# The last four half stores issued by SyncE and ScalarE, and a final addition on VectorE instead of GpSimd

## The chip, the cores and the metric

The kernel runs on the 8 cores of one Trainium2 chip. Every core executes the same program on its own share of the sequences, with all the weights. A core has a matrix engine (TensorE, PE), a vector engine (VectorE, DVE), an activation engine (ScalarE, ACT), a general engine (GpSimd, POOL) and a synchronising engine (SyncE, SP) that here only issues transfers. Each engine runs its own list of instructions in order, and semaphores tie the lists together. The metric is the device time of the slowest core in microseconds.

## The reference

The reference embeds tokens, convolves them, and adds an attention and a mixture of experts. Cut to what matters:

```python
h = relu(causal_conv(fake_quant(emb)[tokens], fake_quant(conv)))       # (32, 512, 128)
u = layernorm(h)
h = h + softmax(tanh(u @ W @ u.T)) @ u
u = layernorm(h)                                                       # rows of 128
probs = softmax(u @ gate_w + mean(ins @ rmod_w))                       # 8 experts
combine = top-2 of probs, one_hot times weight
eo = einsum('nl,eld->end', u, expert_w) + expert_b
mod = gam[:, None, None] * eo + bet[:, None, :]
h = h + einsum('ne,end->nd', combine, mod)
```

## The kernel before

32 sequences of 512 tokens are split over 8 cores, so a core has B = 4 sequences, numbered 0 to 3. A sequence is four tiles of 128 tokens by 128 channels (J = 4). What the engines do for one sequence is interleaved with the others in an order that is written out by hand, one list of calls for each engine; there is no scheduler.

At the end of a sequence stands the mixture of experts. For each tile, TensorE computes all eight experts in two PSUM banks of four. VectorE multiplies each of the four even-bank experts by its combine weight and accumulates it into `acc` (`add_expert`, L1327: four instructions a tile). ScalarE scales the four others into `y_odd` (`y_out`, L917). GpSimd sums those four, for two tiles in one go: first two and two into `half_sums` (L1720), then the rest into `odd_sum` (L1726); both are in `add_odd`. Last, GpSimd adds `acc` and `odd_sum` into `out_sb` for the pair of tiles (`finish_on_pool`, L1736) and raises `finished[b][pair]` by two. For tiles 2 and 3 of the last sequence this is done otherwise: TensorE sums `y_odd` in a PSUM bank (`sum_odd`, L645), and VectorE adds bank and `acc` into `out_sb` (`finish_from_bank`, L1334, one tile each). A function `finish`, which does on VectorE what `finish_on_pool` does on GpSimd, is there but nothing calls it.

`out_sb[b]` holds a sequence as 128 partitions by 512 floats: tiles 0 and 1 are the first half, tiles 2 and 3 the second. A token row block of a partition is contiguous in DRAM, so a store of a whole sequence moves 128 rows of 2 KB, and a half store 128 rows of 1 KB. SyncE issues every store. It waits for both pairs of sequences 0, 1 and 2 in turn and stores each whole (L380, 256 KB). Then it waits for the first half of sequence 3, stores it, waits for the second half, and stores it (L385, 128 KB each). At last it waits until all five stores have landed (`out_stored`), which ends the block.

What GpSimd does near the end is set by its list: `finish_on_pool(1, 0, 2)`, `add_odd(3, 0, 2)`, `finish_on_pool(2, 2, 2)`, `finish_on_pool(3, 0, 2)`. The arguments are the sequence, the first tile and the number of tiles. VectorE's list ends with the accumulates of sequence 3, `finish_from_bank(3, 2)` and `finish_from_bank(3, 3)`. ScalarE's ends with `y_out(3, 3)`.

Of the kernel before, what the change touches and what calls it, by code (L numbers as in the profile page):

```python
# [5 lines left out]
def tower_kernel(  # L6
# [32 lines left out]
    B, S = tokens.shape  # L39
# [4 lines left out]
    J = S // P  # L44
# [15 lines left out]
    out_rows = out.rearrange("b (p j) d -> b p j d", j=J)  # L60

    ctx = ExitStack()
    with ctx:
# [3 lines left out]
        def sem(name):  # L67
            return ctx.enter_context(nc.semaphore(name))
# [80 lines left out]
        def sets(name, shape, dt, n=B):  # L149
            return [sb(f"{name}{i}", shape, dt) for i in range(n)]  # L150
# [54 lines left out]
        out_sb = sets("out_sb", [P, J, D], fp32)  # L205
# [27 lines left out]
        out_stored = sem("out_stored")  # L233
# [100 lines left out]
        finished = [[sem(f"finished{b}_{pair}") for pair in range(J // 2)] for b in range(B)]  # L334
# [28 lines left out]
        @block.sync  # L363
        def _(sp):
            sp.dma_start(emb[0:112, :], emb_weight[0:112, :]).then_inc(loaded["emb"], 16)
            sp.dma_start(emb[112:V, :], emb_weight[112:V, :]).then_inc(loaded["emb"], 16)
            sp.dma_start(attn_w[:, :], attn_weight).then_inc(loaded["attn"], 16)
            sp.dma_start(gate_w[:, :], gate_weight).then_inc(loaded["gate"], 16)
            sp.dma_start(ins_w[:, :], instructions[0, :, :]).then_inc(loaded["small"], 16)
            sp.dma_start(gamma_w[:, :], gamma_weight).then_inc(loaded["small"], 16)  # L370
            sp.dma_start(rmod_w[:, :], rmod_weight).then_inc(loaded["small"], 16)
            sp.dma_start(expert_b[:, :], expert_bias).then_inc(loaded["bias"], 16)
            sp.dma_start(expert_w[:, :, :], expert_weight.rearrange("e l d -> l e d")).then_inc(loaded["expert"], 16)
            sp.dma_start(beta_w[:, :, :], beta_weight.rearrange("e h d -> h e d")).then_inc(loaded["beta"], 16)

            for b in range(B - 1):

                for pair in range(J // 2):
                    sp.wait_ge(finished[b][pair], 2)
                sp.dma_start(out_rows[b, :, :, :], out_sb[b][:, :, :]).then_inc(out_stored, 16)  # L380
            for half in range(2):

                js = slice(half * J // 2, (half + 1) * J // 2)
                sp.wait_ge(finished[B - 1][half], 2)
                sp.dma_start(out_rows[B - 1, :, js, :], out_sb[B - 1][:, js, :]).then_inc(out_stored, 16)  # L385
            sp.wait_ge(out_stored, 16 * (B + 1))

        @block.tensor
        def _(pe):
# [407 lines left out]
        def _(act):  # L797
# [108 lines left out]
            def y_out(b, j):  # L906

                i = b * J + j
                if j == 0:
                    act.wait_ge(pick_step[b], PICK_Y)  # L910
                act.wait_ge(y_odd_mm, i + 1)
                if i >= 8:

                    act.wait_ge(halves_done, i - 7)
                for n in range(HE):
                    y = y_slot(b, j)[0][1][:, n * D:(n + 1) * D]
                    last = nc.scalar.activation(y_odd[i // 2 % 4][:, i % 2, n, :], y, ACT.Copy,  # L917
                                                scale=combine_y[b][:, j, HE + n:HE + n + 1])
                last.then_inc(y_odd_done, 1)
# [74 lines left out]
            y_out(3, 2)  # L994
            y_out(3, 3)

        @block.vector
        def _(dve):
            count = [0]
# [331 lines left out]
            def finish_from_bank(b, j):  # L1331
                dve.wait_ge(acc_step[j % 2], ((b * J + j) // 2 + 1) * HE)
                dve.wait_ge(sum_mm, SUMMED.index((b, j)) + 1)
                nc.vector.tensor_tensor(out_sb[b][:, j, :], ps_ffn[2 + j % 2][:, 0:D], acc[b][:, j, :], ALU.add)\  # L1334
                  .then_inc(finished[b][j // 2], 1)
# [232 lines left out]
            add_expert(3, 3, 3)  # L1568
            finish_from_bank(3, 2)
            finish_from_bank(3, 3)  # L1570

        @block.gpsimd
        def _(pool):
# [155 lines left out]
            def finish_on_pool(b, j, tiles):  # L1729

                i = b * J + j
                js = slice(j, j + tiles)
                for n in range(tiles):
                    pool.wait_ge(acc_step[(j + n) % 2], (i // 2 + 1) * HE)
                pool.wait_ge(odd_added, i + tiles)
                nc.gpsimd.tensor_tensor(out_sb[b][:, js, :], acc[b][:, js, :],  # L1736
                                        odd_sum[i // 2 % 4][:, j % 2:j % 2 + tiles, :], ALU.add)\
                  .then_inc(finished[b][j // 2], tiles)
# [32 lines left out]
            finish_on_pool(1, 0, 2)  # L1771
            add_odd(3, 0, 2)
            finish_on_pool(2, 2, 2)
            finish_on_pool(3, 0, 2)


# [29 lines left out]
```

## Time and profile before

| | |
|---|---|
| median of 3 runs | 83.02 us (82.93 to 83.03) |
| profiled execution, its own time | 83.06 us |
| its span, slowest core (first to last instruction) | 81.0 us |
| busy, share of the span: PE, DVE, ACT, POOL | 91%, 83%, 72%, 64% |
| bytes written by a core | 1.05 MB |

The rows below are of core 0, the slowest, unless they name another. Times in them are microseconds from the start of the span. A timeline row gives start, length, engine, line, operation, the tiles written and read, their shapes, and how many instructions were merged into the row; SPq and ACTq are the queues from which SyncE and ScalarE issue transfers, and the length of such a row is that of the issue, not of the transfer. An instruction's recorded length reaches past the start of the next one on its engine, so two in a row overlap a little. Shares of busy time are means over the whole program; the change touches its last few microseconds only, so it is those that have to be read.

### The profile page before, as it was taken

What the parts mean: (1) busy time and instruction counts of PE and PEld (TensorE: products, weight loads), DVE (VectorE), ACT (ScalarE), POOL (GpSimd) and SP (SyncE); (2) the same over time, 40 slices, a digit from 0 to 9 for tenths busy, and PEclk for the clock granted to TensorE, in tenths of its full rate; (3) what the DMA queues carried; (4) which work ended last, traced back from release to release, by engine and by line L of the source; (5) the groups of instructions that cost most, each with busy time, mean ns of one, the idle gap of its engine ahead of it and who ended that gap; (6) DMA issues with size and microseconds to landing.
All of it is one profiled execution on the core that took longest, in us unless ns stands there. A gap on an engine that the chain in (4) does not pass through costs nothing.

```text
span 81.0 us, 1849 instructions; the slowest of 8 cores (80.3 to 81.0 us)
## 1 busy us (share of the span) xinstructions
PE 73.6 (91%) x541; PEld 49.2 (61%) x541; DVE 67.1 (83%) x317; ACT 58.1 (72%) x139; POOL 51.7 (64%) x109
## 2 busy tenths in 40 slices
PE   4998997999999999999999999999869999999700
PEld 3686996485549965698354598987424434446600
DVE  4859899879873679688997999999999989999900
ACT  1819627997899989999799995109779894996000
POOL 5584048508504856177979739650998899999950
PEclk9999999999999999999999999999999999999999
DMA  0239600000000000000000000000000300000333
GB/s 10 59 68 288 174 12 0 0 0 4 0 0 0 4 8 0 0 0 0 0 0 0 4 8 0 0 0 0 0 8 0 129 0 4 0 0 0 129 131 128
DMA packets 3493, 2.37 MB, mean 29 GB/s; under 512 B 494, under 2 KB 3100, under 8 KB 3484
## 3 DMA queue, kind: packets, MB, share of 16 engines
q1 hardware_dynamic: 3450, 2.25, 9.1%
q8 instruction: 4, 0.07, 0.3%
q14 instruction: 5, 0.04, 0.2%
q10 hardware_dynamic: 34, 0.01, 0.0%
HBM read 1.21 MB, written 1.05 MB: 28 GB/s over the span
## 4 chain that ended last, share of the span: by engine, by line
PE 71%; DVE 12%; issue 4%; ACT 4%; POOL 3%; POOLq 2%; ACTq 0%
PE ps_o L593 13%; PE ps_s L566 10%; PE ps_y L670 9%; DVE acc L1327 7%; PE ps_b L393 5%; PE ps_s L544 4%; PE ps_o L587 3%; PE ps_a L528 3%; PE ps_a L553 3%; PE ps_s L670 3%; PE ps_o L513 2%; PE ps_o L492 2%; PE ps_y L482 2%; PE ps_b L610 2%; POOL half_sums L1720 2%
## 5 line engine op out<-in xcount | busy, mean ns | idle before, releaser
L1327 DVE SCALAR_TENSOR_TENSOR acc<-ps_y,combine_y,acc 128x128 f32<-128x128 f32 x36 | 12.4, 345 | 0.6 <-PE ps_y L670 0.4
L917 ACT ACTIVATE y_odd<-ps_y,combine_y 128x128 f32<-128x128 f32 x36 | 10.3, 377 | 2.7 <-PE ps_y L670 2.4
L593 PEld LDWEIGHTS ps_o<-u,probs 128*128 128x128 f32 x96 | 11.3, 192 | 0.4 <-ACT probs L890 0.2
L593 PE MATMUL ps_o<-u,probs 128*128 128x129 f32 x96 | 11.5, 276 | 0.0
L1720 POOL TENSOR_TENSOR half_sums<-y_odd 128x512 f32<-128x512 f32 x7 | 8.9, 1271 | 0.0
L890 ACT ACTIVATE probs<-th 128x1024 f32<-128x1024 f32 x8 | 8.4, 1056 | 0.1
L880 ACT ACTIVATE th<-ps_s,unscale 128x512 f32<-128x512 f32 x12 | 7.8, 689 | 0.4 <-PE ps_s L566 0.4
L670 PE MATMUL ps_y<-expert_hi,h2T_hi 128*128 128x512 f16 x18 | 6.8, 380 | 0.6 <-ACT y_odd L917 0.6
L1327 DVE SCALAR_TENSOR_TENSOR acc<-ps_s,combine_y,acc 128x128 f32<-128x128 f32 x20 | 6.9, 345 | 0.1
L1672 POOL TENSOR_TENSOR rstd<-var,minus_half 128x4 f32<-128x4 f32 x4 | 4.1, 1017 | 4.5 <-DVE var L1173 4.3
L670 PE MATMUL ps_y<-expert_lo,h2T_hi 128*128 128x512 f16 x18 | 6.8, 379 | 0.0
L670 PE MATMUL ps_y<-expert_hi,h2T_lo 128*128 128x512 f16 x18 | 6.8, 379 | 0.0
L917 ACT ACTIVATE y_odd<-ps_s,combine_y 128x128 f32<-128x128 f32 x20 | 5.8, 389 | 0.8 <-PE ps_s L670 0.8
L393 PE MATMUL ps_b<-warm 128*128 128x256 f16 x21 | 5.0, 390 | 1.1 <-DVE warm L1348 1.1
L1726 POOL TENSOR_TENSOR odd_sum<-half_sums 128x256 f32<-128x256 f32 x7 | 5.1, 726 | 1.1 <-POOL half_sums L1720 0.3
L1736 POOL TENSOR_TENSOR out_sb<-acc,odd_sum 128x256 f32<-128x256 f32 x7 | 5.0, 727 | 0.2 <-POOL odd_sum L1726 0.2
L1204 DVE SCALAR_TENSOR_TENSOR h<-ps_o,inv_z,h 128x128 f32<-128x128 f32 x16 | 4.9, 346 | 0.2
L855 ACT ACTIVATE u<-h,shift,rstd 128x128 f32<-128x128 f32 x12 | 4.9, 486 | 0.0
L566 PE MATMUL ps_s<-pT_hi,uT_hi 128*128 128x512 f16 x12 | 4.6, 380 | 0.0
L566 PE MATMUL ps_s<-pT_hi,uT_lo 128*128 128x512 f16 x12 | 4.6, 379 | 0.0
L566 PE MATMUL ps_s<-pT_lo,uT_hi 128*128 128x512 f16 x12 | 4.5, 379 | 0.0
L1645 POOL TENSOR_TENSOR probs_lo<-probs,probs_hi 128x1024 f16<-128x1024 f32 x2 | 4.3, 2131 | 0.2
(283 smaller groups left out, 215.9 us busy)
## 6 DMA issues: line engine op xcount, KB each, us to landing
out_dram<-out_sb SPq DMA_DIRECT2D x3, 256.0 KB, 2.1
expert_w<-in_L_ffn_expert_w_dram SPq DMA_DIRECT2D x1, 512.0 KB, 4.1
beta_w<-in_L_ffn_beta_w_dram SPq DMA_DIRECT2D x1, 512.0 KB, 5.3
out_dram<-out_sb SPq DMA_DIRECT2D x2, 128.0 KB, 2.1
attn_w<-n_attention_weights_dram SPq DMA_DIRECT2D x1, 64.0 KB, 3.0
emb<-in_L_tok_emb_weight_dram SPq DMA_DIRECT2D x1, 56.0 KB
conv<-n_L_tok_conv_weight_dram ACTq DMA_DIRECT2D x1, 1.0 KB
emb<-in_L_tok_emb_weight_dram SPq DMA_DIRECT2D x1, 6.5 KB
```

Of the source, the lines that this page charges most:

```text
L393: nc.tensor.matmul(bank[:, 0:256], warm[:, 0:P], warm[:, 0:256], start=True, stop=True)
L566: last = nc.tensor.matmul(ps_s[t % 2][:, :], u[b][:, t * P:(t + 1) * P], p[b][:, :], start=(n == 0), stop=(n == 2))
L593: last = nc.tensor.matmul(o, probs[b % 2][:, t, s * P:(s + 1) * P], u1[b][:, t, 0:D + 1], start=(t == 0), stop=(t == J - 1))
L670: last = nc.tensor.matmul(banks[half][:, :], h[b][:, rows], w[:, es, :], start=(n == 0), stop=(n == 2))
L855: nc.scalar.activation(u1[b][:, j, 0:D], h1[b][:, j, :], ACT.Identity, bias=shift1[b][:, j:j + 1], scale=rstd1[b][:, j:j + 1]).then_inc(u1 ...
L880: nc.scalar.activation(th[t // 2][:, t % 2, :], ps_s[t % 2][:, :], ACT.Tanh, scale=unscale[:, 0:1] if b else 1.0)\
L890: nc.scalar.activation(probs[b % 2][:, 2 * pair:2 * pair + 2, :], th[pair][:, :, :], ACT.Exp)\
L917: last = nc.scalar.activation(y_odd[i // 2 % 4][:, i % 2, n, :], y, ACT.Copy, scale=combine_y[b][:, j, HE + n:HE + n + 1])
L1327: nc.vector.scalar_tensor_tensor(acc[b][:, j, :], y_slot(b, j)[0][0][:, e * D:(e + 1) * D], combine_y[b][:, j, e:e + 1], acc[b][:, j, :], ...
L1720: nc.gpsimd.tensor_tensor(halves, odd[:, :, 0:HE // 2, :], odd[:, :, HE // 2:HE, :], ALU.add)\
L1726: nc.gpsimd.tensor_tensor(odd_sum[pair % 4][:, j % 2:j % 2 + tiles, :], halves[:, :, 0, :], halves[:, :, 1, :], ALU.add).then_inc(odd_adde ...
L1736: nc.gpsimd.tensor_tensor(out_sb[b][:, js, :], acc[b][:, js, :], odd_sum[i // 2 % 4][:, j % 2:j % 2 + tiles, :], ALU.add)\
```

## The change

SyncE stores only sequences 0 and 1 whole. Sequences 2 and 3 are stored in halves. SyncE issues their first halves, that of sequence 2 first; ScalarE issues their second halves at the end of its list, that of sequence 3 first. The first pair of tiles of sequence 3 is added by VectorE, with the function `finish`, after its two additions from banks, and no longer by GpSimd. The final wait counts six stores.

```diff
-            for b in range(B - 1):
+            for b in range(B - 2):
                 for pair in range(J // 2):
                     sp.wait_ge(finished[b][pair], 2)
                 sp.dma_start(out_rows[b, :, :, :], out_sb[b][:, :, :]).then_inc(out_stored, 16)
-            for half in range(2):
-                js = slice(half * J // 2, (half + 1) * J // 2)
-                sp.wait_ge(finished[B - 1][half], 2)
-                sp.dma_start(out_rows[B - 1, :, js, :], out_sb[B - 1][:, js, :]).then_inc(out_stored, 16)
-            sp.wait_ge(out_stored, 16 * (B + 1))
+            for b in (B - 2, B - 1):
+                sp.wait_ge(finished[b][0], 2)
+                sp.dma_start(out_rows[b, :, 0:J // 2, :], out_sb[b][:, 0:J // 2, :]).then_inc(out_stored, 16)
+            sp.wait_ge(out_stored, 16 * (B + 2))
...
             y_out(3, 3)
+            for b in (B - 1, B - 2):
+                act.wait_ge(finished[b][1], 2)
+                act.dma_start(out_rows[b, :, J // 2:J, :], out_sb[b][:, J // 2:J, :]).then_inc(out_stored, 16)
...
             finish_from_bank(3, 2)
             finish_from_bank(3, 3)
+            finish(3, 0, 2)
...
             finish_on_pool(2, 2, 2)
-            finish_on_pool(3, 0, 2)
```

The stores at the end of SyncE's list, one row an instruction; `finished2_1` is the semaphore of sequence 2, second pair. Before and after in one:

```order
 L380 DMA out_dram<-out_sb 128x512 [waits finished0_1,finished0_0]
 L380 DMA out_dram<-out_sb 128x512 [waits finished1_1,finished1_0]
-L380 DMA out_dram<-out_sb 128x512 [waits finished2_1,finished2_0]
-L385 DMA out_dram<-out_sb 128x256 [waits finished3_0]
-L385 DMA out_dram<-out_sb 128x256 [waits finished3_1]
+L384 DMA out_dram<-out_sb 128x256 [waits finished2_0]
+L384 DMA out_dram<-out_sb 128x256 [waits finished3_0]
 L63 UNCONDITIONAL_BRANCH [waits out_stored]
```

Of the last three stores two stay with SyncE, both first halves, and neither waits for a second half any more. The two second halves stand on ScalarE behind its last activations:

```order
 L917 ACTIVATE y_odd<-ps_s,combine_y 128x128 [waits halves_done,y_odd_mm]
 L917 ACTIVATE y_odd<-ps_s,combine_y 128x128 x3
+L999 DMA out_dram<-out_sb 128x256 [waits finished3_1]
+L999 DMA out_dram<-out_sb 128x256 [waits finished2_1]
 L63 UNCONDITIONAL_BRANCH
```

Nothing of ScalarE's own work stands behind these two waits. VectorE's list ends, in the changed kernel, as follows (the lines are four higher there, so L1338 is L1334 of before):

```order
L1331 SCALAR_TENSOR_TENSOR acc<-ps_y,combine_y,acc 128x128 [waits acc_step0]
L1331 SCALAR_TENSOR_TENSOR acc<-ps_s,combine_y,acc 128x128 [waits acc_step1] x2
L1338 TENSOR_TENSOR out_sb<-ps_b,acc 128x128 [waits sum_mm,acc_step0]
L1338 TENSOR_TENSOR out_sb<-ps_a,acc 128x128 [waits sum_mm,acc_step1]
L1348 TENSOR_TENSOR out_sb<-acc,odd_sum 128x256 [waits acc_step1,odd_added,acc_step0]
L63 UNCONDITIONAL_BRANCH
```

The row L1348 is new: it reads `acc` and `odd_sum`, both in SBUF, and waits for GpSimd's odd sum. On GpSimd one of the two last additions is gone, and the rest of its list is as it was.

## Rows read from the trace of the kernel before

**Rows 1.** Spans and clocks, of the slowest and the fastest core.
```profile
core 0: 81.0 us, clock 1.000
...
core 4: 80.3 us, clock 0.996
```

**Rows 2.** Chain that ended last, its end: start, length, engine, tile, line.
```profile
76.66 0.12 POOL out_sb L1736
```

**Rows 3.** Timeline of GpSimd, its last instructions.
```profile
70.36 1.42 POOL L1736 TENSOR_TENSOR out_sb<-acc,odd_sum 128x256 f32<-128x256 f32 x2
...
75.98 0.73 POOL L1726 TENSOR_TENSOR odd_sum<-half_sums 128x256 f32<-128x256 f32 x1 [0.17 <-POOL half_sums L1720]
76.66 0.72 POOL L1736 TENSOR_TENSOR out_sb<-acc,odd_sum 128x256 f32<-128x256 f32 x1
...
76.66 1.40 POOL L1736 TENSOR_TENSOR out_sb<-acc,odd_sum 128x256 f32<-128x256 f32 x2
```

**Rows 4.** Timeline of VectorE, its last two instructions.
```profile
76.36 0.28 DVE L1334 TENSOR_TENSOR out_sb<-ps_b,acc 128x128 f32<-128x128 f32 x1
76.56 0.28 DVE L1334 TENSOR_TENSOR out_sb<-ps_a,acc 128x128 f32<-128x128 f32 x1
```

**Rows 5.** Timeline of SyncE's queue: its last four store issues, two merged in the last row.
```profile
74.60 0.36 SPq L380 DMA_DIRECT2D out_dram<-out_sb  x1
77.46 0.33 SPq L380 DMA_DIRECT2D out_dram<-out_sb  x1
78.09 0.83 SPq L385 DMA_DIRECT2D out_dram<-out_sb  x2
```

**Rows 6.** Stores: issue lengths (ns, min/median/max); size, us from issue to landing.
```profile
L385 SPq DMA_DIRECT2D out_dram<-out_sb x2: 332/387/442, 78.1 to 78.5; - x2
...
out_dram<-out_sb SPq DMA_DIRECT2D x3, 256.0 KB, 2.1
...
out_dram<-out_sb SPq DMA_DIRECT2D x1, 128.0 KB, 2.0
...
out_dram<-out_sb SPq DMA_DIRECT2D x2, 128.0 KB, 2.1
```

**Rows 7.** SyncE's waits (us in total, times, longest), and its last compare (ns, start).
```profile
SPq L63 <- DMA out_dram<-out_sb: 1.7, 1, 1.7
...
L63 SPq COMPARE_BRANCH x1: 33/33/33, 80.6 to 80.6; - x1
```

**Rows 8.** Timeline of ScalarE: its first issue at the start, its last activations.
```profile
0.80 0.53 ACTq L798 DMA_DIRECT2D conv<-n_L_tok_conv_weight_dram  x1
...
73.98 1.14 ACT L917 ACTIVATE y_odd<-ps_s,combine_y 128x128 f32<-128x128 f32 x4 [0.80 <-PE ps_s L670]
```

**Rows 9.** VectorE's instructions grouped by line and shape: busy us, mean ns.
```profile
L1327 DVE SCALAR_TENSOR_TENSOR acc<-ps_y,combine_y,acc 128x128 f32<-128x128 f32 x36 | 12.4, 345 | 0.6 <-PE ps_y L670 0.4
L1314 DVE SCALAR_TENSOR_TENSOR acc<-ps_a,unscale,h 128x512 f32<-128x512 f32 x1 | 0.7, 744 | 0.0
```

**Rows 10.** GpSimd's expo_gam (ns, min/median/max), and timeline of its third with VectorE beside it.
```profile
L1704 POOL TENSOR_TENSOR expo_gam<-expo,gam_y x4: 250/254/402, 34.3 to 62.6; 128x32 f32<-128x32 f32 x4
...
60.40 0.19 DVE L1253 SCALAR_TENSOR_TENSOR ps_a<-below,first_wins 128x32 f32<-128x32 f32 x1
60.50 0.19 DVE L1262 SCALAR_TENSOR_TENSOR ps_b<-pick,below 128x32 f32<-128x32 f32 x1
...
60.39 0.40 POOL L1704 TENSOR_TENSOR expo_gam<-expo,gam_y 128x32 f32<-128x32 f32 x1
```

**Rows 11.** Windows at the end: each engine's busy time, PEclk, DMA share, GB/s.
```profile
78.20:78.40 0.20, 0.00 (x0) 0.00 (x0) 0.00 (x0) 0.00 (x0) 0.00 (x0) 1.00 0.57 215
...
79.20:79.40 0.20, 0.00 (x0) 0.00 (x0) 0.00 (x0) 0.00 (x0) 0.00 (x0) 1.00 0.92 302
...
79.80:80.00 0.20, 0.00 (x0) 0.00 (x0) 0.00 (x0) 0.00 (x0) 0.00 (x0) 1.00 0.22 67
```

**Rows 12.** A load at the start: queue, size, us from issue to landing.
```profile
attn_w<-n_attention_weights_dram SPq DMA_DIRECT2D x1, 64.0 KB, 3.0
```

## The prediction

> **What bounds the kernel now.** I began with the spans and clocks of the cores [rows 1]: all eight take 80.3 to 81.0 us at a granted clock near 1.0, so no core stands out and TensorE's clock plays no part in what follows. Core 0 is the slowest and is the one that I read. The chain of work that ended last [rows 2] comes next. Its last step on an engine is GpSimd's addition into out_sb. The chain names only what engines do; behind it lie stores, and so I turned to SyncE's own queue and to the landing times. The reader should see two things there.
>
> First, GpSimd performs two out_sb additions back to back at 76.66, 1.40 us together [rows 3]: sequence 2, second half, which ends at 76.66 + 0.72 = 77.38, and sequence 3, first half, which ends at 78.06. VectorE, which adds the second half of sequence 3, has been done since 76.56 + 0.28 = 76.84 [rows 4].
>
> Second, three stores stand in a row on SyncE behind these [rows 5]: sequence 2 whole at 77.46, the first half of sequence 3 at 78.09, and the second half straight behind it. The last two together take 0.83 us; the longer takes 0.44 [rows 6], so the last issue starts at 78.09 + 0.83 - 0.44 = 78.48. The half at 78.09 lands after 2.0 us; the two average 2.1, so the last takes 2.2 [rows 6] and lands at 80.6. That is where SyncE's compare of the store semaphore stands, after a wait of 1.7 us on out_dram [rows 7]. From there to the end of the span (81.0) lie 0.4 us of closing steps. **So the end is: last issue at 78.48, plus a landing, plus 0.4.** The last issue is late for two reasons, namely 0.68 us of a second GpSimd addition (78.06 - 77.38) and 0.39 us of another store's issue in front of it (78.48 - 78.09). Nothing in the tail waits for TensorE or ScalarE: ScalarE's last activation ends at 73.98 + 1.14 = 75.12 [rows 8].
>
> **The change, part by part.** *The addition of sequence 3, first half, moves from GpSimd to VectorE.* GpSimd loses 0.68 us behind 77.38. VectorE gains one addition of 128x256 elements, after its two additions from banks. Its inputs are there: the odd sum of that pair ends at 75.98 + 0.73 = 76.71 [rows 3]. The two bank additions start 0.20 apart [rows 4], so the new one may start at about 76.76. Its duration: 0.28 us for 128 elements [rows 4], and from 128 to 512 elements the accumulate instructions go from 345 to 744 ns [rows 9], or 1.04 ns an element; so 0.28 + 128 x 1.04 ns = 0.415 us, and it ends at 77.18 if nothing hinders it.
>
> It is not clear that nothing does. From 76.76 on, VectorE adds two tensors in SBUF while GpSimd does the same with the second half of sequence 2. VectorE's accumulates read PSUM and SBUF, so the rows of the tail do not show such a pair side by side. One row elsewhere does: at 60.39 GpSimd's expo_gam took 402 ns, against a median of 254 for its like [rows 10], and it is the only one of the four beside which VectorE ran two instructions with both inputs in SBUF (L1253 at 60.40 and L1262 at 60.50, 32 elements each, 0.19 us each, their usual time) [rows 10]. So such instructions do get in each other's way; there GpSimd paid 0.15 us. Here the later of the two additions ends between 77.38 (no hindrance) and 77.38 + 0.72 = 78.10 (VectorE's held back to the pace of GpSimd's 0.72 us). Between these I take the two going one behind the other: what is added behind 77.38 is VectorE's work, 0.415 us with its start or 256 x 1.04 ns = 0.27 us without. I take the middle, 0.33 us, so **77.71**. It is the same number whichever is held, since both release a store: VectorE's that of sequence 3 on SyncE, GpSimd's that of sequence 2 on ScalarE.
>
> The Trainium skill, SBUF — State Buffer, section Who interferes with whom, says that a VectorE instruction with two SBUF inputs contends with a GpSimd instruction that reads SBUF, and that the pair of ports is an exclusive lock, held for the whole instruction by whichever starts first. By that rule VectorE would wait until 77.38 and end at 77.80, which makes the forecast below 0.09 us longer. The trace agrees that they contend, 402 ns against 254, but not on who waits: expo_gam starts first there, and VectorE's two keep their 0.19 us.
>
> *Sequence 2 is stored in halves, its first half on SyncE.* That half's addition is one of the pair at 70.36 [rows 3], so its store goes out right behind that of sequence 1 (issued at 74.60, 0.36 us [rows 5]), near 75.0, and lands near 77.1. It leaves the tail. What hides it are the two microseconds and more between it and the next store; if they were gone it would cost an issue of 0.33 to 0.44 us.
>
> *The second halves are stored by ScalarE, sequence 3 first.* ScalarE is idle from 75.12, so its wait holds up nothing. Sequence 3's second half is ready at 76.84 and goes out then; ScalarE's first issue at the start took 0.53 us [rows 8], so it is free again by 77.39, just when GpSimd's addition ends without collision, and well before 77.71. Only one wait is queued behind another there: the store of sequence 2 behind the wait for sequence 3. It costs nothing, as 76.84 comes before 77.38. SyncE's last store no longer stands behind another's issue either: 0.39 us gone.
>
> *Transfers.* Before, 512 KB go out from 78.2 to 79.9 with the 16 engines nearly full throughout [rows 11]. Now 384 KB are left, the first 128 KB of them issued at 76.86. A store moves its first bytes some 0.8 us after its issue starts (77.46 against 78.2), and 128 KB at the 302 GB/s of 79.2 to 79.4 [rows 11] take 0.43 us. The first half is through by 78.1, and the store issued at 77.2 or 77.4 by 78.6, when the last one's bytes begin (77.73 + 0.8 = 78.5). I therefore give the last store the 2.0 us of the half at 78.09, not the 2.2 of the one that had another right ahead of it [rows 6].
>
> **Sum.** Last release 77.71; issue 0.02 us later at 77.73, as SyncE's at 77.46 and 78.09 came 0.08 and 0.03 behind the ends of the additions; landing 79.73. Before, the landing is 78.48 + 0.44 + 1.7 = 80.62 [rows 6, 7]. Saved: 0.89 us. The profiled execution took 83.06 us with a span of 81.0, so 2.0 lie around the span and do not change: 82.17. The median of the runs shown is 0.04 lower, so 82.13; rounded, **82.15**.
>
> **The rivals.**
> 1. *The additions do not hinder each other.* Then VectorE releases SyncE's store at 77.18 and the last issue is ScalarE's at 77.40 to 77.42. Now two halves are 0.2 us apart, so landing 2.0 to 2.2: 79.4 to 79.6, 1.0 to 1.2 us saved, **81.9** (81.8 to 82.0). For it: three of four expo_gam keep their time, and VectorE never lost any beside it. Against it: the fourth.
> 2. *Both run at GpSimd's pace.* Release 78.10, issue 78.12, landing 80.12, saved 0.50: **82.5** (up to 82.7 with the slower landing). For it: GpSimd takes 0.72 us for what VectorE would do in 0.415, so a shared path may be busy most of that time. Against it: 0.15 us lost beside two instructions.
> 3. *Slower: stores on two queues land later.* Before, all late stores go through SyncE's queue, and none shows what a second one costs. Where both queues issued, at the start, attn_w with 64 KB took 3.0 us to land [rows 12]. If the last store takes 3.0, behind a collision that releases it at 77.80 (VectorE's 0.415 whole), it lands at 80.82, 0.2 later than now: **83.2**. It decides from a landing of about 2.8 us. Against it: attn_w stood between many small loads of weights, and a whole sequence of 256 KB takes 2.1 [rows 6].
> 4. *It doesn't do what it says.* ScalarE could reach its stores late if the order put them ahead of work or behind a wait; rows of the order show them last, and its idle time from 75.12 says it is not late. No chance of its own.
>
> **How the numbers follow.** Collision, one behind the other: 0.50, 82.15 (82.0 to 82.4). No hindrance: 0.27. GpSimd's pace: 0.14. Later landing: 0.09, of which 0.04 is over 83.2 and 0.05 lies within 0.2% of now. About 0.2% (0.17 us) is what a measurement can tell from no change. So faster 0.90, same 0.06 (with a hundredth of the third case), slower 0.04. The range reaches from the low end of the free case to the high end of the case at GpSimd's pace, 81.8 to 82.7, and leaves out the later landing and the edges, 0.15 or so.
>
> **What would show it.** SyncE: stores near 75.0 and at 77.2 to 77.8, its compare near 79.8. ScalarE: stores near 76.86 and at 77.4 to 77.8. VectorE: an addition of 128x256 that starts near 76.76; 0.41 us means that it was not held, over 0.7 that it was. GpSimd: the out_sb addition at 76.66 with 0.72 us, or about 1.0 if that one was held. If both keep their time, the first rival holds. The forecast is wrong if a landing leaves 1.9 to 2.2 us, if ScalarE's issue takes well over 0.5 us, or if anything ahead of 76.6 moves, where nothing was changed.

## The result, and the profile after

The changed kernel takes **81.95 us** (median of 4 runs, 81.86 to 82.21) against 82.97 (82.90 to 83.03, 4 runs) for the kernel before on the same chip: a ratio of 0.988, 95% interval 0.987 to 0.989, or 1.02 us. The forecast was 82.15 with a range of 81.8 to 82.7. The profiled execution took 81.89 us.

The spans and clocks of the cores, the slowest and the fastest, against [rows 1]:

```profile
core 1: 80.2 us, clock 1.000
...
core 3: 79.7 us, clock 0.999
```

Core 1 is the slowest now, so the rows below are of core 1; its tail runs about 0.1 us later than that of core 0 before, as GpSimd's odd sum shows (76.08 here, 75.98 in [rows 3]). The chain of work that ended last has a new end, where [rows 2] had GpSimd:

```profile
76.94 0.83 DVE out_sb L1348
```

The timeline of the tail, with GpSimd, VectorE, ScalarE and SyncE one after another, answers to [rows 3, 4, 5, 8] (start, length, engine, line, operation):

```profile
76.08 0.73 POOL L1731 TENSOR_TENSOR odd_sum<-half_sums 128x256 f32<-128x256 f32 x1 [0.17 <-POOL half_sums L1725]
76.76 0.72 POOL L1741 TENSOR_TENSOR out_sb<-acc,odd_sum 128x256 f32<-128x256 f32 x1
...
76.67 0.28 DVE L1338 TENSOR_TENSOR out_sb<-ps_a,acc 128x128 f32<-128x128 f32 x1
76.94 0.83 DVE L1348 TENSOR_TENSOR out_sb<-acc,odd_sum 128x256 f32<-128x256 f32 x1
...
76.99 0.90 ACTq L999 DMA_DIRECT2D out_dram<-out_sb  x2
...
74.71 0.36 SPq L380 DMA_DIRECT2D out_dram<-out_sb  x1
75.12 0.42 SPq L384 DMA_DIRECT2D out_dram<-out_sb  x1
...
77.79 0.33 SPq L384 DMA_DIRECT2D out_dram<-out_sb  x1
```

VectorE's new addition and GpSimd's last one start 0.18 us apart. GpSimd keeps its 0.72 us and ends at 77.48; VectorE's takes 0.83 and ends at 77.77. SyncE's last store follows at 77.79. The first half of sequence 2 has gone out at 75.12, far ahead of the tail.

Issue to landing of the stores of core 1 (size, us), as in [rows 6]:

```profile
out_dram<-out_sb SPq DMA_DIRECT2D x2, 256.0 KB, 2.3
out_dram<-out_sb SPq DMA_DIRECT2D x2, 128.0 KB, 2.1
out_dram<-out_sb ACTq DMA_DIRECT2D x2, 128.0 KB, 2.0
```

SyncE's waits of core 1 (us in total, times, longest), as in [rows 7]:

```profile
SPq L384 <- DVE out_sb L1348: 2.2, 1, 2.2
SPq L63 <- DMA out_dram<-out_sb: 1.7, 1, 1.7
```

The last store is released by VectorE, and behind it SyncE waits for landings as long as before. Its compare (ns, start), among the instructions of line 63:

```profile
L63 SPq COMPARE_BRANCH  x1: 32/32/32, 79.8 to 79.8; - x1
```

So the same chain sets the end as before (an addition, a store, its landing, 0.4 us of closing steps), with a last issue at 77.79 where 78.48 stood, and a landing at 79.8 where 80.6 stood.

What the sum of the prediction took as fixed has moved too. Device time less the longest span was 2.04 us in the profiled execution before (83.06, with a span of 81.02) and is 1.72 in this one (81.89, with 80.17). In all four runs of the changed kernel it lies between 1.69 and 1.76, and in 16 of the kernel before between 1.96 and 2.07. Taken over the runs, the span shrank from 81.0 to 80.28 on average, 0.72 us; **the other 0.30 us of the gain are outside the span**, where the profile has no instructions at all. Half of the experiments are about these.

### The profile page after: what moved, and what is told of

The parts are those of the page before. It is cut to its first block, busy times and chain, and to the rows that moved or that the text cites. A ratio compares the mean times of both kernels' runs of the same rounds, so it can differ in the third digit from the quotient of the medians.

```text
span 80.2 us, 1849 instructions; the slowest of 8 cores (79.7 to 80.2 us)
## 1 busy us (share of the span) xinstructions
PE 73.8 (92%) x541; PEld 49.1 (61%) x541; DVE 67.8 (85%) x318; ACT 58.2 (73%) x139; POOL 50.8 (63%) x108
## 4 chain that ended last, share of the span: by engine, by line
PE 72%; DVE 17%; ACT 4%; issue 3%; ACTq 0%; DVEq 0%
PE ps_o L593 13%; DVE acc L1331 11%; PE ps_s L566 10%; PE ps_y L670 9%; PE ps_b L393 5%; PE ps_s L544 4%; PE ps_o L587 3%; PE ps_a L528 3%; PE ps_s L670 3%; PE ps_a L553 3%; PE ps_o L513 2%; PE ps_o L492 2%; PE ps_y L482 2%; PE ps_b L610 2%; PE ps_y L405 2%
## 5 line engine op out<-in xcount | busy, mean ns | idle before, releaser
L1741 POOL TENSOR_TENSOR out_sb<-acc,odd_sum 128x256 f32<-128x256 f32 x6 | 4.3, 727 | 0.2 <-POOL odd_sum L1731 0.2
```

## The experiments

Each edit is against the changed kernel, unless it says before. "Around" is device time less the longest span.

**One part alone: the stores.** The addition goes back to GpSimd.

```diff
-            finish(3, 0, 2)
+            finish_on_pool(3, 0, 2)
```

> The changed kernel with the addition of sequence 3, first half, back on GpSimd: only the stores are split and shared out. Theory (the end is the last release of a half, plus one issue, plus a landing of 2.0 us): GpSimd releases the two halves 0.68 us apart again, near 77.4 and 78.06; SyncE issues the last store near 78.1, 0.4 us earlier than before because no other issue stands ahead of it, and it lands after 2.0 us instead of 2.2. Some 0.5 us faster than before, 82.4 to 82.5, and 0.4 to 0.5 slower than the changed kernel. Rival (the gain is the earlier addition, the stores do nothing): same as before, 83.0. Rival (the gain is two queues): as fast as the changed kernel, 81.95.

82.21 us; ratio to before 0.990 (0.989 to 0.992). GpSimd's and SyncE's last rows in its timeline:

```profile
76.69 1.40 POOL L1740 TENSOR_TENSOR out_sb<-acc,odd_sum 128x256 f32<-128x256 f32 x2
...
78.12 0.33 SPq L384 DMA_DIRECT2D out_dram<-out_sb  x1
```

The last issue moves from 78.48 to 78.12 and the span to 80.5, half a microsecond less; around it lie 1.72. The stores alone bring 0.80 of the 1.02 us, 0.5 in the span, as expected, and 0.3 around it, which was not.

**The other part alone: the addition.** The kernel before, with

```diff
             finish_from_bank(3, 3)
+            finish(3, 0, 2)
...
-            finish_on_pool(3, 0, 2)
```

> The kernel before with the one addition moved to VectorE, stores as they were (sequence 2 whole, then two halves, all on SyncE). Theory: the last issue comes near 78.2 instead of 78.48, but the 512 KB of the three stores keep the transfer engines full from 78.3 on, as they did before (78.2 to 79.9), so the end hardly moves: 0 to 0.15 us faster, 82.85 to 82.97. Rival (issue times alone set the end): 0.3 us faster, 82.7. Rival (the addition is the whole gain): 82.0.

82.97 against 83.01; ratio 1.000 (0.999 to 1.001). VectorE's addition and SyncE's stores:

```profile
76.83 0.83 DVE L1344 TENSOR_TENSOR out_sb<-acc,odd_sum 128x256 f32<-128x256 f32 x1
...
77.45 0.33 SPq L380 DMA_DIRECT2D out_dram<-out_sb  x1
77.83 0.91 SPq L385 DMA_DIRECT2D out_dram<-out_sb  x2
```

The addition ends at 77.66, 0.40 earlier than GpSimd's in [rows 3], but SyncE now issues three stores back to back, at 77.45, 77.83 and 78.31, and the last goes out only 0.17 earlier. 512 KB still leave at the end. With the stores split, the same move was worth 82.21 - 81.95 = 0.26 us: an earlier release counts only where the queue and the transfers are free for it.

**No collision: both additions on VectorE.** Sequence 2 is finished by VectorE too, ahead of sequence 3.

```diff
             finish_from_bank(3, 3)
+            finish(2, 2, 2)
             finish(3, 0, 2)
...
-            finish_on_pool(2, 2, 2)
```

> The changed kernel with the second half of sequence 2 added on VectorE as well, ahead of sequence 3's first half, so that GpSimd does nothing beside VectorE's two additions. Theory (VectorE's 0.83 us in the changed kernel is 0.41 us of its own and a wait for GpSimd's addition beside it): both additions take 0.41 us, start some 0.33 us apart from about 76.8 on, release their stores near 77.2 and 77.55, and the end comes 0.1 to 0.2 us earlier than in the changed kernel, 81.75 to 81.85. Rival (VectorE needs 0.83 us for such an addition in any case): 0.83 us each, the last release near 78.4, 0.6 us slower than the changed kernel, 82.6.

81.97 us; ratio 0.987 (0.986 to 0.989), level with the changed kernel. VectorE's additions on the slowest core by length (ns, min/median/max):

```profile
L1348 DVE TENSOR_TENSOR out_sb<-acc,odd_sum x2: 416/416/417, 76.8 to 77.1; 128x256 f32<-128x256 f32 x2
```

Without GpSimd beside it the addition takes 0.416 us, which the prediction had worked out as 0.415. The last issue comes at 77.55; counted from GpSimd's last odd sum on the same core (75.98 here, 76.08 in the changed kernel), that is 0.14 earlier. Of the 0.1 to 0.2 us that were expected nothing is gained, as the landings of the halves lengthen (the same columns as above):

```profile
out_dram<-out_sb SPq DMA_DIRECT2D x2, 128.0 KB, 2.4
out_dram<-out_sb ACTq DMA_DIRECT2D x2, 128.0 KB, 2.3
```

Three halves are issued within 0.66 us (76.89 to 77.55) here. Over the eight cores the last of them lands 2.1 to 2.4 us after its issue, against 2.0 to 2.2 in the changed kernel. That the halves wait for each other's bytes fits the busy share of the transfer engines, 1.01 in every 0.2 us from 78.4 to 79.0, but no run tests it by itself. So the collision costs next to nothing in the end: take it away, and the last store needs longer to land by about as much.

**Who is held: VectorE first.** GpSimd does two small memsets of new, unused tiles ahead of its last addition, so that it starts later.

```diff
+            nc.gpsimd.memset(spare[:, :], 0.0)
+            nc.gpsimd.memset(spare2[:, :], 0.0)
             finish_on_pool(2, 2, 2)
```

> The changed kernel with two memsets of unused tiles on GpSimd (128x128 and 128x4) ahead of its addition of sequence 2, second half, so that this addition starts some 0.25 us later and VectorE's starts first. Theory (of two instructions with two SBUF inputs the one that reads first goes through, the other waits): VectorE's addition takes 0.42 us instead of 0.83, and GpSimd's, which starts near 76.95, takes longer than its 0.72, about 0.85 to 1.0. The last release is then GpSimd's, near 77.8 to 77.95, and the end some 0.1 to 0.2 us later than in the changed kernel. Rival (GpSimd always goes first): VectorE takes 0.83 or more and GpSimd 0.72 again. Rival (VectorE is slow beside any GpSimd instruction, by sharing): both take longer, VectorE near 0.6.

82.02 us; ratio 0.989 (0.987 to 0.990). The two additions in the timeline:

```profile
76.88 0.43 DVE L1350 TENSOR_TENSOR out_sb<-acc,odd_sum 128x256 f32<-128x256 f32 x1
...
76.89 0.99 POOL L1743 TENSOR_TENSOR out_sb<-acc,odd_sum 128x256 f32<-128x256 f32 x1
```

The roles are exchanged: VectorE keeps its length, and GpSimd's grows by 0.27 us, on all eight cores. The last store is now ScalarE's, and the time is about the same, as the prediction said it would be whichever is held.

**Is a second queue needed? SyncE alone.** The four halves in the order in which they become ready, all from SyncE.

```diff
-            for b in (B - 2, B - 1):
-                sp.wait_ge(finished[b][0], 2)
-                sp.dma_start(out_rows[b, :, 0:J // 2, :], ...
+            for b, half in ((B - 2, 0), (B - 1, 1), (B - 2, 1), (B - 1, 0)):
+                js = slice(half * J // 2, (half + 1) * J // 2)
+                sp.wait_ge(finished[b][half], 2)
+                sp.dma_start(out_rows[b, :, js, :], ...
...
-            for b in (B - 1, B - 2):
-                act.wait_ge(finished[b][1], 2)
-                act.dma_start(out_rows[b, :, J // 2:J, :], ...
```

> The changed kernel with all four half stores on SyncE, in the order in which they are released: sequence 2 first half, sequence 3 second half, sequence 2 second half, sequence 3 first half. Theory (order and halves matter, the second issuing engine hardly does): the issues come near 75.0, 76.95, 77.45 and 77.85 where the changed kernel has its last at 77.7 to 77.8, so 0 to 0.15 us slower than the changed kernel, 81.95 to 82.1. Rival (the second queue is the gain): back to 82.4 or more.

82.34 us; ratio 0.992 (0.990 to 0.993). VectorE's addition, and SyncE's last three stores, merged into one row (their issues start at 76.90, 77.44 and 77.82):

```profile
76.87 0.83 DVE L1343 TENSOR_TENSOR out_sb<-acc,odd_sum 128x256 f32<-128x256 f32 x1
...
76.90 1.36 SPq L384 DMA_DIRECT2D out_dram<-out_sb  x3
```

The last store stands 0.12 us behind the end of the addition (77.70), where it stood 0.02 behind in the changed kernel: that is what the issue ahead of it costs. The span averages 80.30, against 80.28. **Inside the span ScalarE as a second issuer is worth a tenth of a microsecond at most.** Yet the kernel is 0.39 us slower, so its time lies nearer to the rival's 82.4 than to the theory's 81.95 to 82.1; but 0.31 of it lie around the span: 2.03 us there, as before the change.

**ScalarE waits, and stores nothing.** The same, with ScalarE's two waits left in place at the end of its list.

```diff
             for b in (B - 1, B - 2):
                 act.wait_ge(finished[b][1], 2)
-                act.dma_start(out_rows[b, :, J // 2:J, :], ...
```

> All four half stores on SyncE, as in the run with SyncE alone, and ScalarE waits at its end for the two second halves without issuing anything. The question is the time around the span: 2.0 us with all stores on SyncE (kernel before, the addition alone, SyncE alone), 1.7 us where ScalarE issues stores at its end (changed kernel, stores only, both additions on VectorE). Theory A (it goes with a late transfer on ScalarE's queue): 2.0 us around the span, 82.3. Theory B (it goes with ScalarE reaching its end late): 1.7 us, 82.0. Theory C (it goes with the number of stores that SyncE issues, five and more against four): 2.0 us, 82.3.

82.13 us; ratio 0.990 (0.988 to 0.991). The span averages 80.42, and 1.72 us lie around it. Two waits that guard nothing take away the 0.31 us around the span (the time falls by 0.21, as the span came out 0.12 longer in these runs), so it is no matter of which queue carries a transfer.

**The early half from ScalarE.** ScalarE stores only the first half of sequence 2, at the end of its list; SyncE issues the other three. Against the kernel with SyncE alone:

```diff
-            for b, half in ((B - 2, 0), (B - 1, 1), (B - 2, 1), (B - 1, 0)):
+            for b, half in ((B - 1, 1), (B - 2, 1), (B - 1, 0)):
...
             y_out(3, 3)
+            act.wait_ge(finished[B - 2][0], 2)
+            act.dma_start(out_rows[B - 2, :, 0:J // 2, :], ...
```

> ScalarE issues only the half store that is ready early (sequence 2, first half), right after its last activation at 75.1, and SyncE the other three halves in the order of their release. Theory A (the time around the span goes with a late transfer on ScalarE's queue): 1.7 us around the span and a span as with SyncE alone, 82.0. Theory B (it goes with ScalarE reaching its end late, after 77): 2.0 us, 82.3. Theory C (it goes with SyncE issuing five stores or more): 2.0 us, 82.3, as SyncE issues five here.

82.12 us; ratio 0.990 (0.988 to 0.991); span 80.28, around it 1.86, between the two levels and in line with none of the theories. ScalarE's activations and its store in the timeline:

```profile
74.01 0.37 ACT L916 ACTIVATE y_odd<-ps_s,combine_y 128x128 f32<-128x128 f32 x1 [0.80 <-PE ps_s L669]
74.02 0.38 ACTq L997 DMA_DIRECT2D out_dram<-out_sb  x1
74.27 0.88 ACT L916 ACTIVATE y_odd<-ps_s,combine_y 128x128 f32<-128x128 f32 x3
```

ScalarE's last activation ends at 75.15, as before the change. The store stands behind it in the list, but it goes out at 74.02, ahead of three of the four activations in front of it, and not after 75.1 as expected. So ScalarE ends its list no later than before, and the time around the span still falls by 0.17 us.

**Bytes: sequence 2 whole.** ScalarE stores the second half of sequence 3 and then all of sequence 2; SyncE stores the first half of sequence 3.

```diff
+            act.wait_ge(finished[B - 1][1], 2)
+            act.dma_start(out_rows[B - 1, :, J // 2:J, :], ...
+            for pair in range(J // 2):
+                act.wait_ge(finished[B - 2][pair], 2)
+            act.dma_start(out_rows[B - 2, :, :, :], ...
```

> The changed kernel with sequence 2 stored whole by ScalarE after sequence 3's second half, so that its first 128 KB don't leave early. Theory (bytes count as well as the last issue): from 77.7 on 512 KB instead of 384 KB go through the transfer engines, which at 300 to 340 GB/s is 0.4 us more; the end comes 0.2 to 0.4 us later than in the changed kernel, 82.15 to 82.35. Rival (only the last issue counts): as the changed kernel, 81.95.

82.36 us; ratio 0.992 (0.991 to 0.993). The issues stand where they do in the changed kernel, with the last at 77.73, but SyncE's half lands later:

```profile
out_dram<-out_sb SPq DMA_DIRECT2D x1, 128.0 KB, 2.5
```

128 KB more in the tail cost 82.36 - 81.95 = 0.41 us between the medians. In the means over the runs 0.28 us of it are in the span (80.56 against 80.28) and 0.05 around it (1.77 against 1.72), so the 0.43 that the prediction gave such a half at 302 GB/s is too much. The rival, that only the last issue counts, falls.

**Only the wait, on the kernel before.** Two kernels: before, with ScalarE waiting at its end for the second half of sequence 3; and before, with ScalarE waiting for that, the second half of sequence 2 and the first half of sequence 3 in turn. Nothing else differs from before.

```diff
             y_out(3, 3)
+            act.wait_ge(finished[B - 1][1], 2)
```
```diff
             y_out(3, 3)
+            for b, pair in ((B - 1, 1), (B - 2, 1), (B - 1, 0)):
+                act.wait_ge(finished[b][pair], 2)
```

> The kernel before, with one line more: ScalarE, after its last activation (ended at 75.1), waits for the second half of sequence 3 (ready at about 76.8). No store, addition or queue is changed. Open is why about 0.3 us of the gain lies outside the span (2.04 us before, 1.72 after). Theory A, that it goes with how late ScalarE reaches the end of its list: the span stays at 81.0, between 1.7 and 1.9 lie around it, 82.7 to 82.9 in all. Theory B, that the wait matters only where a store was moved as well: nothing moves, 83.0 with 2.0 around the span.

> The kernel before, with ScalarE waiting at its end for the three last half sequences in turn, the last ready at about 78.1. No store, addition or queue is changed. Theory A, that what lies around the span goes with how late ScalarE ends: span 81.0, 1.7 around it, 82.7 in all, and no more than the other run if 76.8 is late enough already. Theory B, that it needs a moved store too: 83.0, 2.0 around the span. If instead ScalarE's late end held back the closing steps, the span would grow and the time would be over 83.0.

The first takes 82.84 (ratio 0.998, 0.997 to 0.999), with 1.84 around the span in the mean of 11 runs; the second 82.72 (0.997, 0.996 to 0.998), with 1.73 around it. Both have spans of 81.0, as before. When ScalarE leaves its list (line 63, start in us) is seen in the trace of the first and of the second:

```profile
L63 ACTq COMPARE_BRANCH  x1: 38/38/38, 77.1 to 77.1; - x1
```

and

```profile
L63 ACTq COMPARE_BRANCH  x1: 33/33/33, 78.2 to 78.2; - x1
```

The theory that it needs a moved store falls: on an engine that has nothing left to do, one wait gives 0.13 us and three give 0.25, with nothing else changed.

**ScalarE until all has landed.** The changed kernel, with one wait more.

```diff
+            act.wait_ge(out_stored, 16 * (B + 2))
```

> The changed kernel, with ScalarE waiting at the end of its list, behind its two stores, until all six stores have landed (about 79.8), as SyncE does. In the runs so far what lies around the span was 2.0 us with ScalarE's list ending at 75.1, 1.84 at 76.9 and 1.72 at 77.5 to 78.1. Theory A, that it goes on shrinking with a later end: under 1.65 around a span of 80.3, 81.9 or less. Theory B, that it has a floor that is reached by 78: 1.72, 81.95 to 82.0. Theory C, that it matters when ScalarE ends against SyncE, and ending together costs: over 1.75 around, or a span longer than 80.3, over 82.05.

82.19 us, six runs from 81.92 to 82.48; ratio 0.990 (0.988 to 0.992). The span is 80.25, but around it lie 1.74 to 2.28. ScalarE and SyncE leave their lists together (the instructions of line 63):

```profile
L63 SPq COMPARE_BRANCH  x1: 33/33/33, 79.9 to 79.9; - x1
L63 ACTq COMPARE_BRANCH  x1: 38/38/38, 79.9 to 79.9; - x1
```

Neither a steady further gain nor the floor of 1.72: three of six runs have under 1.85, three have 2.07 and more.

**TensorE late as well.** The changed kernel, with TensorE waiting at its end for the second half of sequence 2.

```diff
             sum_odd(3, 3)
+            pe.wait_ge(finished[B - 2][1], 2)
```

> The changed kernel, with TensorE waiting at the end of its list (its last matmul ends at about 76.4) for the second half of sequence 2, which GpSimd's last addition gives at about 77.5. Nothing else is changed. Theory A, that the early end of any engine adds time around the span: less than 1.72 around it, 81.6 to 81.9 with a span of 80.3. Theory B, that it was ScalarE's early end alone: 1.72, 81.95 to 82.0, as the changed kernel.

82.00 us; ratio 0.987 (0.985 to 0.988), 1.71 around a span of 80.24: the same as the changed kernel. It was not the early end of just any engine.

All kernels, by the number of instructions that the edit adds at the end of ScalarE's list, as the trace records them (a store carries its wait, and two waits can be one record, as with the three waits on the kernel before). The end of ScalarE's list is that of the profiled execution; times in us, span and around as means over the runs:

| kernel | added on ScalarE | ScalarE's list ends | time | span | around |
|---|---|---|---|---|---|
| before | 0 | 75.2 | 82.97 | 80.97 | 2.02 |
| before, addition moved | 0 | 75.2 | 82.97 | 80.97 | 2.03 |
| SyncE alone | 0 | 75.2 | 82.34 | 80.30 | 2.03 |
| early half from ScalarE | 1 | 75.2 | 82.12 | 80.28 | 1.86 |
| before, ScalarE waits to 77 | 1 | 77.2 | 82.84 | 81.01 | 1.84 |
| SyncE alone, ScalarE waits | 2 | 77.8 | 82.13 | 80.42 | 1.72 |
| both additions on VectorE | 2 | 77.9 | 81.97 | 80.25 | 1.73 |
| TensorE late as well | 2 | 77.9 | 82.00 | 80.24 | 1.71 |
| stores only | 2 | 78.0 | 82.21 | 80.50 | 1.72 |
| **the changed kernel** | 2 | 78.0 | 81.95 | 80.28 | 1.72 |
| before, ScalarE waits to 78 | 2 | 78.3 | 82.72 | 81.00 | 1.73 |
| VectorE first | 2 | 78.5 | 82.02 | 80.35 | 1.72 |
| sequence 2 whole | 3 | 78.1 | 82.36 | 80.56 | 1.77 |
| until all has landed | 3 | 80.1 | 82.19 | 80.25 | 1.97 |

The experiments were laid out to test how late ScalarE's list ends. In nearly all of them a longer list is also a later one, so they leave a rival that none of the expectations names: that the time around the span goes with how many instructions stand there. The early half from ScalarE parts the two. Its list ends at 75.2 as in the kernels with 2.02 and 2.03, but with one instruction added it has 1.86, close to the 1.84 of the other kernel with one added, whose list ends 2 us later. So the lateness alone does not give the order of the rows, and the number does as far as two added instructions. With three the time around goes up again. No run adds an instruction to ScalarE's list and leaves all else as it was, its end included, so the number is not shown to be the cause either.

## Why the prediction was right, and where it was not

**What bounds the kernel: right.** The end moved with the last store's issue and its landing, and ahead of 76.6 nothing moved by more than 0.05 us on core 0, from profile to profile.

**The collision: right, and well sized.** It was the likeliest case at 0.50, and the row L1348 shows it: 0.83 us against 0.416 alone. The prediction put 0.27 to 0.415 us of VectorE's work behind the end of GpSimd's addition and took 0.33; measured are 77.77 - 77.48 = 0.29, near the lower bound, the elements without the start. On core 0, whose frame the prediction used, the addition ends at 77.70 and the last issue is at 77.73; forecast were 77.71 and 77.73. The first rival (no hindrance, 81.9) and the second (both at GpSimd's pace, 82.5) fall by the rows of the two additions, although the first lies closest in time: it would have had the right number for a wrong reason.

By the rule of the Trainium skill, SBUF — State Buffer, section Who interferes with whom, as the prediction applied it, VectorE had to wait for the whole of GpSimd's instruction and end 0.42 us behind it. The section says that the ports are held for the whole instruction of VectorE's 2-port modes; of two SBUF inputs it says that they contend. The runs agree that one waits for the other and that either can be the one. The time that the prediction drew from the rule is too long by 0.13 us, as VectorE ends 0.29 behind. Whether GpSimd lets go before its recorded end, or VectorE's start passes while it waits, no run tells. Who waits goes by the order where it is clear: with GpSimd 0.18 us ahead VectorE waits. With starts 0.01 apart, in either order, GpSimd waited (in [rows 10], and with the memsets), so the prediction's remark that [rows 10] speak against the rule said too much: a lead of 0.01 in the records does not tell who comes first.

**The stores: right in sum, the credit misplaced.** ScalarE's issues took 0.37 us, inside the bound of 0.53, and they hindered nobody. But the prediction put the 0.39 us of the last store's place down to the sharing with ScalarE. SyncE alone, in the order of readiness and with one half early, loses only 0.10 of it (0.12 against 0.02 behind the addition). The Trainium skill, DMA: Bandwidth & Descriptors, section Issuing engines are not separate DMA queues, says that several issuers save only the time of issuing; the spans of the two kernels, 80.30 and 80.28, agree.

**Transfers: right.** The last store lands 2.0 us after its issue as forecast, and ScalarE's at 2.0 as well; the third rival, that two queues land later (83.2, slower), falls. How close it is to the limit shows in the kernel with both additions on VectorE, where 0.14 us of earlier issue were lost to longer landings. Of the 0.89 us to be saved, core 0 shows all from profile to profile (its last half issued at 77.73), the slowest cores 0.85 (81.02 to 80.17), and the means over the runs 0.7, as in other executions of the changed kernel the slowest core took up to 80.5.

**The step that failed: "so 2.0 lie around the span and do not change".** They fell to 1.72, and the waits alone on the unchanged kernel show it: 82.97 to 82.72 with the same span. The forecast was thus 0.17 us too hopeful inside the span (0.89 against 0.72) and blind outside it (0 against 0.30). The misses have opposite signs; with the 0.05 by which the kernel before ran faster here than in the first runs (82.97, 83.02), they leave the 0.2 us by which 82.15 was too high. That the forecast came as near as that is in part luck: the two misses cancel in part.

**What stays open.** Why the time around the span depends on ScalarE, and on what of it. The trace ends where the span does. A few instructions more at the end of ScalarE's list are enough (before, with only waits). A late end is not needed, as the early half from ScalarE shows, and the number of added instructions, which fits up to two, fails with three: 1.77 in one kernel and a scatter from 1.74 to 2.28 in the other, where ScalarE also ends beside SyncE. No version ran clearly faster than the changed kernel: the ones with both additions on VectorE (0.987) and with TensorE waiting (0.987) have intervals that overlap its own.

## What to carry to other kernels

At the end of a kernel, count back from the last landing: issue late data in the order in which it becomes ready, take out early what is ready early, and speed up the last producer only when queue and transfers are free for it, since alone it gave nothing here and with the split stores a quarter of a microsecond. Before crediting a second issuing engine, let the first one issue the same pieces in the same order; and before moving an element-wise addition to VectorE beside GpSimd, expect the two to go one behind the other. Compare device time with the span in every run: a gain that no instruction shows may sit outside, and an experiment with a bare wait can tell it from the change.

## What the runs showed of the hardware that was not expected

The time outside the recorded span is no constant of the chip. It was 2.02 to 2.03 us with nothing added at the end of ScalarE's list, 1.84 and 1.86 with one instruction more, 1.71 to 1.73 with two, and 1.77 and 1.97 with three, with spans of 80.2 to 81.0 us in no order with it. One wait more on TensorE, which moved its end from 76.5 to 77.7, did nothing to it.

Two additions of 128x256 with both inputs in SBUF, one on VectorE (0.416 us alone) and one on GpSimd (0.72 alone), do not share. One keeps its time to 0.01 us, and the other ends 0.29 us (VectorE behind) or 0.58 us (GpSimd behind: 77.88 against 77.30) after it.

ScalarE issued a store ahead of activations that stand in front of it in its list: at 74.02, with the last of the four activations ending at 75.15.
